# Issuing the final output writes from ScalarE's queue instead of SyncE's, in an eight-core transformer-and-experts kernel

## The chip, the cores and the metric

The kernel runs on all 8 cores of one Trainium2 chip. There is one program for all cores. Core c works on batch row c // 2 and on one half, c % 2, of its 4096 tokens. The cores exchange nothing. The metric is the device time of the slowest core in microseconds (us).

## The reference, cut to what matters

The input x has 4 rows of 4096 tokens of width 1024. The output is x after two residual blocks:

```python
x = x + attn_block(layernorm(x))   # gated scan over the tokens, attention with 8 heads,
                                   # FFN of 4096, fusing matmul, layernorm
x = x + ffn_block(layernorm(x))

def ffn_block(x):
    scores = softmax(x @ gate_w + gate_b)
    weights, indices = top_k(scores, 2)            # of 8 routed experts
    routed_all = swiglu(x, rw1, rb1, rw2, rb2, rw3, rb3)
    routed = sum(weights * routed_all[indices])
    shared = swiglu(x, sw1, sb1, sw2, sb2, sw3, sb3).mean(axis=0)   # 2 shared experts
    return shared + routed
# swiglu: (silu(x @ w1 + b1) * (x @ w2 + b2)) @ w3 + b3, w1 and w2 1024 x 2048, w3 2048 x 1024
```

## The kernel before, in words

The code is one long list of operations. `Prog.add` records each with the keys that it reads and writes. `_schedule` works out which semaphores it must wait for, and `emit` gives every engine its own operations in the order in which they were recorded. So each engine, and each DMA queue that is issued from an engine, works through its list strictly in order. An operation that waits holds up everything behind it on its engine.

A DMA may be issued from SyncE ("sync", SP in the profile), GpSimd ("gpsimd", POOL) or ScalarE ("scalar", ACT). Each of the three has a number of semaphores, called slots (`N_SLOTS`): 12 for sync, 12 for gpsimd, 4 for scalar. The k-th DMA of a queue takes slot k modulo that number, and before it is issued its engine waits until the DMA that used the slot before has landed. Before the change nothing in the program is issued from ScalarE.

All DMAs that go through the helper `dma` have line 307 in the profile. The tile names tell them apart.

The change is in the last stage, "p5", the experts. It begins at about 4878 us of the span and lasts to its end. A core has 2048 tokens there and treats them in two halves of 1024 (`for th in range(2)`). Both halves use the same buffers. For a half:

- SP loads the normalized tokens, transposed, into y2h (y2hs, 128 partitions x 8 x 1024, bf16) with eight DMAs of 256 KB, from y2T_d. The four of tokens 0 to 511 must have landed before a matmul on those, the other four before one on tokens 512 to 1023. y2h may be overwritten when the last matmul that reads it is done. Then SP loads acc (accs, 4096 KB, f32), the running sum, from out1_d. acc is first read after the first expert's first part.
- For each of ten experts (8 routed, 2 shared): the first part runs over 16 column blocks (mcg) and two groups of 512 tokens (tg). Eight matmuls at L1605 into psA (w1, y2h), eight at L1618 into psB (w2, y2h), then ScalarE's silu of psA into s1b (L1631), then VectorE's product with psB into glub (L1640). psA and psB have two halves each that take turns, so TensorE can be two groups (32 matmuls) ahead of ScalarE and VectorE, and no more. During the first expert of a half, eight small gate computations lie between (L1508, L1523 and some VectorE operations).
- The second part of the expert reads glub and w3e and no longer y2h: 16 times 16 matmuls at L1688 into ps5a or ps5b, each 16 followed by VectorE's addition into acc (L1700, for the shared experts L1712).
- The weights w1e, w2e (two buffers each) and w3e (one buffer) are loaded by GpSimd with a cast to bf16. w3e of an expert is loaded as soon as the w3 matmuls of the expert before are done.
- At the end of a half, eight DMAs of 512 KB write acc to out. They wait for VectorE's last addition.

After the second half comes a barrier on SP that waits for everything.

Of the kernel before, what the change touches and what calls it, by code (L numbers as in the profile page):

```python
# [173 lines left out]
def build_nc():  # L174
# [30 lines left out]
    out_h = nc.dram_tensor("out", [T, D], F32, kind="ExternalOutput")  # L205
# [20 lines left out]
    with st0:  # L226
# [79 lines left out]
        def dma(queue, dst_ap, src_ap, reads, writes, tag=""):  # L306
            A(queue, lambda e, d=dst_ap, s=src_ap: e.dma_start(out=d, in_=s),
              reads=list(reads), writes=list(writes), dma=True, tag=tag)
# [162 lines left out]
        def A(engine, fn, reads=(), writes=(), dma=False, tag=""):  # L471
            idx = _A_raw(engine, fn, reads=reads, writes=writes, dma=dma,
                         tag=tag)
            if scan_state["inpump"] or tag in ("scmm", "sctanh", "ascb"):
                return idx
            if engine == "tensor":
                scan_state["credit"] += TOP_COST.get(tag, 150)
            elif (engine in ("vector", "scalar")
                  and scan_state["target"] <= 600.0):
                scan_state["credit"] += VS_COST.get(tag, 260)  # L480
            else:
                return idx
            if scan_state["credit"] >= scan_state["target"]:
                scan_state["inpump"] = True
                n = min(int(scan_state["credit"] // scan_state["target"]), 2)
                scan_state["credit"] -= n * scan_state["target"]
                pump_scan(n)
                scan_state["inpump"] = False
            return idx
# [1005 lines left out]
        for th in range(2):  # L1495
# [65 lines left out]
            for ex in range(10):  # L1561
# [90 lines left out]
                for i8 in range(8):  # L1652
# [31 lines left out]
                    for hf in range(2):  # L1684
# [11 lines left out]
                        gi = th * 8 + i8  # L1696
# [23 lines left out]
                              tag="accs")  # L1720
            for i8 in range(8):
                gi = th * 8 + i8
                dma("sync", out_h.ap()[gi * 128:(gi + 1) * 128, :],
                    acc[:, i8 * 1024:(i8 + 1) * 1024],
                    ["acc"], [f"outd{gi}"], tag="outw")
        tap_copy("wts", wts[:], ["wts"])
# [96 lines left out]
```

How the kernel before makes its waits and increments, by code:

```python
            def body(eng):  # L157
                for op in ops:
                    for dim, c in sorted(op["waits"].items(), key=str):
                        mult = 16 if isinstance(dim, tuple) else 1
                        eng.wait_ge(sems[dim], c * mult)
                    inst = op["fn"](eng)
                    if op["dma"]:
                        inst.then_inc(sems[op["slot"]], 16)
                    elif op["carrier"]:
                        inst.then_inc(sems[op["engine"]], 1)
```

## Time and profile before

| What | us |
|---|---|
| median of the two runs shown | 8885.01 |
| the two runs | 8806.94 and 8963.09 |
| the profiled execution, its time | 8424.54 |
| its span, slowest core (core 0) | 8422.9 |
| spans of the eight cores | 8386.8 to 8422.9 |
| last stage, from the first y2h load to the end (core 0) | 4878.0 to 8422.9 |

The span goes from the first to the last instruction of a core; 1.6 us of the execution's own time lie around it. The profiled execution is 382 and 538 us shorter than the two runs. All positions and durations in this document are those of the profiled execution. Every position is in us from the start of the span, and the core is core 0 where none is named.

### The profile page before, as it was taken

How to read it: one execution, taken by the hardware profiler on the slowest of the kernel's cores; microseconds unless marked ns; L12 is line 12 of the kernel's file. 1: busy time of each engine (PE TensorE's matmuls, PEld its weight loads, DVE VectorE, ACT ScalarE, POOL GpSimd, SP SyncE). 2: the span in 40 equal slices, each digit the busy share in tenths (PEclk: the TensorE clock that was granted, in tenths of full speed). 3: DMA queues.
4: the chain of work that ended last, by engine and by line, in shares of the span. 5: the costliest groups of instructions: out<-in, count | busy, mean ns of one | idle time of the engine just before them, and what ended most of it. 6: DMA issues, size and time to landing. Idle time of an engine off the chain costs nothing.

```text
span 8422.9 us, 93929 instructions; the slowest of 8 cores (8386.8 to 8422.9 us)
## 1 busy us (share of the span) xinstructions
PE 6139.9 (73%) x30507; PEld 2707.9 (32%) x31048; DVE 2325.7 (28%) x4334; ACT 2537.5 (30%) x6186; POOL 233.6 (3%) x277
## 2 busy tenths in 40 slices
PE   3446747567475568568323369999999789999999
PEld 1213314233141122122111133444444334444444
DVE  3332131221313344344342422222222222222221
ACT  4546547465463333233231121111111111111111
POOL 0000000000000000000000000000000000000000
PEclk7667768777686669779556689999999899999999
DMA  2120110201103223322113263354445534535543
GB/s 62 46 63 8 43 48 21 67 10 43 43 22 82 73 53 47 63 40 43 52 50 79 80 123 60 63 88 79 72 68 83 110 60 72 79 63 88 78 73 60
DMA packets 464020, 517.13 MB, mean 61 GB/s; under 512 B 111784, under 2 KB 382376, under 8 KB 463554
## 3 DMA queue, kind: packets, MB, share of 16 engines
q0 software_dynamic: 251680, 304.25, 23.1%
q1 hardware_dynamic: 211874, 206.84, 8.0%
q8 instruction: 271, 4.44, 0.2%
q14 instruction: 195, 1.60, 0.1%
HBM read 756.56 MB, written 54.53 MB: 96 GB/s over the span
## 4 chain that ended last, share of the span: by engine, by line
PE 67%; ACT 9%; DVE 9%; issue 7%; DMA 5%; SPq 1%; DVEq 0%; ACTq 0%; POOLq 0%
PE psA L1605 13%; PE psB L1618 13%; PE ps5a L1688 7%; PE ps5b L1688 7%; ACT halls L522 4%; PE psS L518 4%; DVE ascs L497 2%; ACT expbs L903 2%; PE psA L1226 2%; PE psB L1226 2%; PE ps5b L1198 2%; PE psA L888 1%; PE ps5a L1198 1%; PE ps5a L919 1%; DMA xb<-x_own 1%
## 5 line engine op out<-in xcount | busy, mean ns | idle before, releaser
L522 ACT ACTIVATE halls<-psS,btTs 16x1 bf16<-16x1 f32 x4096 | 1029.1, 251 | 2119.3 <-PE psS L518 2111.6
L518 PE MATMUL psS<-halls,ascs 16*16 16x1 bf16 x4095 | 662.3, 162 | 1267.3 <-ACT halls L522 1090.0
L1605 PE MATMUL psA<-y2hs,w1es 128*128 128x512 bf16 x5011 | 1204.1, 381 | 87.7 <-DMA y2hs<-y2T_d 52.9
L1618 PE MATMUL psB<-y2hs,w2es 128*128 128x512 bf16 x5022 | 1203.0, 380 | 8.5 <-DMA w2es<-rw 3.3
L518 PEld LDWEIGHTS psS<-halls,ascs 16*16 16x16 bf16 x4095 | 334.1, 82 | 2381.6 <-issue 2341.6
L1631 ACT ACTIVATE s1bs<-psA,rb1cs 128x512 bf16<-128x512 f32 x512 | 351.8, 687 | 2353.3 <-PE psA L1605 2283.7
L1640 DVE SCALAR_TENSOR_TENSOR glubs<-psB,rb2cs,s1bs 128x512 bf16<-128x512 f32 x512 | 384.4, 751 | 1408.4 <-PE psB L1618 1355.1
L1605 PEld LDWEIGHTS psA<-y2hs,w1es 128*128 128x128 bf16 x5120 | 500.1, 98 | 686.0 <-issue 87.9
L1618 PEld LDWEIGHTS psB<-y2hs,w2es 128*128 128x128 bf16 x5120 | 500.8, 98 | 610.4 <-issue 7.4
L1688 PE MATMUL ps5a<-w3es,glubs 128*128 128x512 bf16 x2508 | 611.6, 397 | 25.2 <-DVE glubs L1640 21.6
L1688 PE MATMUL ps5b<-w3es,glubs 128*128 128x512 bf16 x2508 | 574.7, 380 | 2.7
L1688 PEld LDWEIGHTS ps5a<-w3es,glubs 128*128 128x128 bf16 x2560 | 256.9, 101 | 358.9 <-issue 86.5
L1688 PEld LDWEIGHTS ps5b<-w3es,glubs 128*128 128x128 bf16 x2560 | 250.3, 98 | 302.2
L919 PE MATMUL ps5a<-vsbs,expbs 128*128 128x129 bf16 x2048 | 302.9, 234 | 18.5 <-ACT expbs L903 9.3
L919 PE MATMUL ps5b<-vsbs,expbs 128*128 128x129 bf16 x2048 | 301.4, 233 | 0.0
L903 ACT ACTIVATE expbs<-psA,negms 128x1024 bf16<-128x1024 f32 x256 | 279.4, 1092 | 53.4 <-PE psA L888 53.3
L903 ACT ACTIVATE expbs<-psB,negms 128x1024 bf16<-128x1024 f32 x256 | 279.0, 1090 | 1.6 <-PE psB L888 1.4
L1631 ACT ACTIVATE s1bs<-psA,sb1cs 128x512 bf16<-128x512 f32 x128 | 87.9, 687 | 580.5 <-PE psA L1605 568.3
L919 PEld LDWEIGHTS ps5a<-vsbs,expbs 128*128 128x128 bf16 x2048 | 179.2, 103 | 113.2 <-issue 51.0
L1700 DVE SCALAR_TENSOR_TENSOR accs<-ps5a,wtss,accs 128x512 f32<-128x512 f32 x128 | 96.1, 751 | 404.1 <-PE ps5a L1688 395.0
L576 ACT ACTIVATE xnbb<-ytg,cln1b,cln1g 128x512 bf16<-128x512 bf16 x256 | 200.7, 797 | 20.3 <-DMA ytg<-ytT_d 20.3
L497 DVE TENSOR_SCALAR ascs<-dltTs,A_fs 16x256 bf16<-16x256 bf16 x256 | 192.3, 751 | 26.4 <-DVE ascs L497 0.9
(278 smaller groups left out, 5332.5 us busy)
## 6 DMA issues: line engine op xcount, KB each, us to landing
w1es<-rw POOLq DMA_DIRECT2D x64, 1024.0 KB, 9.4
w2es<-rw POOLq DMA_DIRECT2D x64, 1024.0 KB, 12.8
w3es<-rw POOLq DMA_DIRECT2D x16, 4096.0 KB, 29.0
ytg<-ytT_d SPq DMA_DIRECT2D x48, 512.0 KB, 3.4
xb<-x_own SPq DMA_DIRECT2D x48, 512.0 KB, 4.1
ytg<-ytT_d SPq DMA_DIRECT2D x20, 1024.0 KB, 5.4
ytg2b<-ytT_d SPq DMA_DIRECT2D x20, 1024.0 KB, 5.5
xbigs<-x_full SPq DMA_DIRECT2D x32, 512.0 KB, 7.2
```

Of the source, the lines that this page charges most:

```text
L497: e.tensor_scalar_mul(ring[:].rearrange("p (t j) -> p t j", j=16)[:, :, j], dltT[:, gsl], A_f[:, j:j + 1]),
L518: A("tensor", lambda e, ring=ring, off=off, hp=hprev: e.matmul(psS[0:16, 0:1], ring[:, off:off + 16], hp, start=True, stop=True), reads=[r ...
L522: A("scalar", lambda e, t=t: e.activation(hall[:, t:t + 1], psS[0:16, 0:1], AF.Tanh, bias=btT[:, t:t + 1]), reads=[PSC, f"btT{t // 512}"], ...
L903: e.activation(expb[ek][:], pse[:], AF.Exp, bias=negm[:, h:h + 1]),
L919: e.matmul(cps[:, co:co + 129], expb[ek][:, u * 512 + qs * 128: u * 512 + (qs + 1) * 128], vsb[:, skc * 258 + hl * 129: skc * 258 + (hl + ...
L1198: e.matmul(pse[:, 0:512], w1c[fb][:, c * 512 + mc * 128: c * 512 + (mc + 1) * 128], xn2T[:, c * 1024 + tg * 512: c * 1024 + (tg + 1) * 512 ...
L1226: e.matmul(pse[:, po:po + 512], h1b[fb][:, mc * 1024 + i8 * 128: mc * 1024 + (i8 + 1) * 128], w2c[fb][:, mc * 1024 + half * 512: mc * 1024 ...
L1605: e.matmul(psA[:, po:po + 512], w1e[wb][:, c * 512 + mc * 128: c * 512 + (mc + 1) * 128], y2h[:, c * 1024 + tg * 512: c * 1024 + (tg + 1) ...
L1618: e.matmul(psB[:, po:po + 512], w2e[wb][:, c * 512 + mc * 128: c * 512 + (mc + 1) * 128], y2h[:, c * 1024 + tg * 512: c * 1024 + (tg + 1) ...
L1631: e.activation(s1b[:, tg * 512:(tg + 1) * 512], psA[:, po:po + 512], AF.Silu, bias=b_[:, eidx * 16 + mcg: eidx * 16 + mcg + 1]),
L1640: e.scalar_tensor_tensor(glub[:, mcg * 1024 + tg * 512: mcg * 1024 + (tg + 1) * 512], psB[:, po:po + 512], b_[:, eidx * 16 + mcg:eidx * 16 ...
L1688: e.matmul(pse[:, 0:512], glub[:, c * 1024 + i8 * 128: c * 1024 + (i8 + 1) * 128], w3e[:, c * 1024 + hf * 512: c * 1024 + (hf + 1) * 512], ...
```

## The change

The eight writes of acc to out, of each half, are issued from ScalarE's queue and no longer from SyncE's. Nothing else is edited.

```diff
             for i8 in range(8):
                 gi = th * 8 + i8
-                dma("sync", out_h.ap()[gi * 128:(gi + 1) * 128, :],
+                dma("scalar", out_h.ap()[gi * 128:(gi + 1) * 128, :],
                     acc[:, i8 * 1024:(i8 + 1) * 1024],
                     ["acc"], [f"outd{gi}"], tag="outw")
```

What stands on SP's queue from the start of the last stage to the end, before the change. A number behind x is a repetition; ds_sync_3 is slot 3 of the sync queue, ds_scalar_0 slot 0 of the scalar queue, and `accs<-out_d` is the load of acc from out1_d:

```order
L307 DMA y2hs<-y2T_d 128x8x128 [waits sem_vector]
L307 DMA y2hs<-y2T_d 128x8x128 x7
L307 DMA accs<-out_d 128x8x1024
L307 DMA out<-accs 128x1024 [waits sem_vector]
L307 DMA out<-accs 128x1024 x7
L307 DMA y2hs<-y2T_d 128x8x128 x4
L307 DMA y2hs<-y2T_d 128x8x128 [waits ds_sync_3]
L307 DMA y2hs<-y2T_d 128x8x128 [waits ds_sync_4]
L307 DMA y2hs<-y2T_d 128x8x128 [waits ds_sync_5]
L307 DMA y2hs<-y2T_d 128x8x128 [waits ds_sync_6]
L307 DMA accs<-out_d 128x8x1024 [waits ds_sync_10,ds_sync_7,ds_sync_8,ds_sync_9]
```

The same place on SP's queue after the change:

```order
L307 DMA y2hs<-y2T_d 128x8x128 [waits sem_vector]
L307 DMA y2hs<-y2T_d 128x8x128 x7
L307 DMA accs<-out_d 128x8x1024
L307 DMA y2hs<-y2T_d 128x8x128 [waits sem_tensor,ds_sync_6]
L307 DMA y2hs<-y2T_d 128x8x128 x3
L307 DMA y2hs<-y2T_d 128x8x128 [waits sem_tensor]
L307 DMA y2hs<-y2T_d 128x8x128 x3
L307 DMA accs<-out_d 128x8x1024 [waits sem_vector,ds_scalar_0,ds_scalar_1,ds_scalar_2,ds_scalar_3]
```

The second half's y2h loads had the output writes, with their wait for VectorE, ahead of them. They now stand directly behind the first half's load of acc and wait for TensorE's matmuls on the old y2h. The load of acc waits for the scalar slots.

ScalarE's queue between the halves, after the change (the silu of the last shared expert, the writes, then the silu and the gate of the second half). Before, the same rows stood there without the five of `out<-accs`:

```order
L1631 ACTIVATE s1bs<-psA,sb1cs 128x512 [waits sem_scalar,sem_tensor,sem_vector] x64
L307 DMA out<-accs 128x1024 [waits sem_vector]
L307 DMA out<-accs 128x1024 x3
L307 DMA out<-accs 128x1024 [waits ds_scalar_0]
L307 DMA out<-accs 128x1024 [waits ds_scalar_1]
L307 DMA out<-accs 128x1024 [waits ds_scalar_2]
L307 DMA out<-accs 128x1024 [waits ds_scalar_3]
L1631 ACTIVATE s1bs<-psA,rb1cs 128x512 [waits sem_tensor]
L1631 ACTIVATE s1bs<-psA,rb1cs 128x512 [waits sem_scalar,sem_tensor,sem_vector]
L1523 ACTIVATE pr8s,stc<-ps5a,sta 128x8 [waits sem_tensor,sem_vector]
```

The eight writes stand ahead of the second half's first silu. The fifth to the eighth each wait until one of the first four has landed.

## Rows read from the trace of the kernel before

**Rows 1.** Cores: span and mean granted TensorE clock of each.
```profile
core 0: 8422.9 us, clock 0.822
core 1: 8416.6 us, clock 0.825
core 3: 8422.8 us, clock 0.824
core 7: 8386.8 us, clock 0.827
```

**Rows 2.** Windows, core 0: end of last first part, w3 part, gap, second half.
```profile
6567.00:6582.00 15.00, 14.64 (x67) 6.44 (x67) 3.08 (x5) 3.08 (x5) 0.87 (x1) 1.00 0.00 1
6582.00:6639.00 57.00, 55.15 (x251) 24.97 (x256) 11.53 (x17) 0.00 (x0) 0.87 (x1) 1.00 0.24 38
6639.00:6686.00 47.00, 0.56 (x2) 0.29 (x3) 0.21 (x1) 0.00 (x0) 1.14 (x1) 0.53 0.95 208
6686.00:6740.00 54.00, 53.48 (x287) 25.26 (x291) 20.10 (x69) 27.60 (x39) 1.75 (x2) 0.96 0.51 131
```

**Rows 3.** Timeline around the halves' border: start, us, engine, line, operation [idle before <-releaser].
```profile
6579.86 1.89 PE L1618 MATMUL psB<-y2hs,w2es 128*128 128x512 bf16 x8
...
6634.72 3.62 PE L1688 MATMUL ps5b<-w3es,glubs 128*128 128x512 bf16 x16
...
6638.52 0.69 DVE L1712 SCALAR_TENSOR_TENSOR accs<-ps5b,accs 128x512 f32<-128x512 f32 x1 [2.76 <-PE ps5b L1688]
6639.10 1.14 POOL L307 DMA_DIRECT2D w3es<-rw  x1 [55.92 <-PE ps5b L1688]
6639.28 6.06 SPq L307 DMA_DIRECT2D out<-accs  x8
6645.38 41.09 SPq L307 DMA_DIRECT2D y2hs<-y2T_d  x8
6685.44 3.57 PE L1605 MATMUL psA<-y2hs,w1es 128*128 128x512 bf16 x8 [47.10 <-DMA y2hs<-y2T_d]
...
6689.17 0.69 ACT L1631 ACTIVATE s1bs<-psA,rb1cs 128x512 bf16<-128x512 f32 x1 [108.31 <-PE psA L1605]
...
6691.06 1.89 PE L1605 MATMUL psA<-y2hs,w1es 128*128 128x512 bf16 x8
```

**Rows 4.** Waits of PE on y2h, cores 1 and 3: total, times, longest.
```profile
PE psA L1605 <- DMA y2hs<-y2T_d: 51.5, 2, 49.5
PE psA L1605 <- DMA y2hs<-y2T_d: 42.8, 1, 42.8
```

**Rows 5.** DMA issues in 6560 to 6720: count, KB each, median us to landing.
```profile
w3es<-rw POOLq DMA_DIRECT2D x1, 4096.0 KB, 41.7
out<-accs SPq DMA_DIRECT2D x8, 512.0 KB, 15.3
accs<-out_d SPq DMA_DIRECT2D x1, 4096.0 KB, 14.7
w2es<-rw POOLq DMA_DIRECT2D x2, 1024.0 KB, 12.5
```

**Rows 6.** The first half's y2h loads (timeline) and the issues of 4870 to 4930.
```profile
4877.95 17.61 SPq L307 DMA_DIRECT2D y2hs<-y2T_d  x8
...
w3es<-rw POOLq DMA_DIRECT2D x1, 4096.0 KB, 70.2
...
y2hs<-y2T_d SPq DMA_DIRECT2D x8, 256.0 KB, 6.4
```

**Rows 7.** The fourth output write of the first half, alone: issue and landing.
```profile
L307 SPq DMA_DIRECT2D out<-accs x1: 1597/1597/1597, 6641.0 to 6641.0; - x1
...
DMA to landing us min/median/max: 14.7/14.7/14.7
```

**Rows 8.** Chain that ended last, second half: groups of matmuls at full rate.
```profile
6696.80 1.73 PE psB L1618 x8
6698.52 1.73 PE psA L1605 x8
```

**Rows 9.** The end: last writes in the timeline, their landings by tile.
```profile
8410.45 7.89 SPq L307 DMA_DIRECT2D out<-accs  x8
...
DMA to landing us min/median/max: 2.8/5.1/5.4
```

## The prediction

> **What bounds the kernel now.** I read the cores first, then the windows around the place of the edit, then the timeline there, and last the DMA issues. The spans of the slowest cores, 0 and 3, are 8422.9 and 8422.8 us and the quickest has 8386.8 [rows 1]. In the last stage TensorE is the bound: in 57 us of w3 matmuls it is busy for 55.15, at a granted clock of 1.00 [rows 2]. There is one hole in it, between the two halves. In the window 6639 to 6686 PE is busy for 0.56 us of 47, the clock is 0.53, and the DMA engines are busy for 0.95 of the time with 208 GB/s [rows 2]. The timeline names the reason: PE's last w3 matmul ends at 6634.72 + 3.62 = 6638.34, its next matmul starts at 6685.44, and the 47.10 us between end with the y2h load [rows 3]. The other cores have such a wait too, 49.5 and 42.8 us on cores 1 and 3 [rows 4].
>
> Why is the load late? Its buffer had been free for a long time: the last matmuls that read y2h begin at 6579.86 and last 1.89 us, to 6581.8 [rows 3]. But SP takes its queue in order, and ahead of the loads stand the output writes, which wait for VectorE's last addition, 6638.52 + 0.69 = 6639.21. So SP issues the writes from 6639.28 to 6645.3, and only then the y2h loads, in 41.09 us, amid 4 MB of writes and the w3e load [rows 3, 5]. The reader is to see that a 2 MB load that could run under 56 us of matmuls runs in the open.
>
> **The change, part by part.**
>
> *The y2h loads move forward.* They now wait for TensorE's last read of y2h, so they start at about 6578 to 6582. PE asks for them at 6638.34, which leaves 56.5 us. In the first half the eight issues took 17.61 us and a load landed 6.4 us (median) after its issue, beside the loads of w1e, w2e and w3e [rows 6]; that makes some 24 us, landed by 6606. Even the 41.09 us of the crowded place, plus 6.4, end at 6629.4 [rows 3, 6]. What runs beside them now is a w1e and a w2e load, landing in 12.5 us [rows 5], not needed until four column blocks into the next expert. I count the load as hidden in full: the gap of 47.1 us goes. With it goes the slow restart: the first 16 matmuls after the gap take from 6685.44 to 6691.06, 5.62 us [rows 3], where two full-rate groups of 8 take 3.46 [rows 8]. That is 2.2 us. Removed: 49.3 us.
>
> *The writes block ScalarE.* What is late next is the silu. ScalarE must issue all eight writes before the second half's first silu, and the fifth to the eighth wait for the landing of the first four. Nothing in this trace is issued from ScalarE, so I take SP's rows. The fourth write was issued at 6641.0 and landed 14.7 us later, at 6655.7 [rows 7]. The eighth can go out then; with 0.7 us for its issue (6.06 / 8 is 0.76 [rows 3]) and 0.69 for the silu [rows 3], psA's first half is free at 6657.1. PE meanwhile does the four groups that it may be ahead, 4 x 1.73 = 6.9 us [rows 8], and a gate of about 0.4, from 6638.34 to 6645.6. New stall: 11.5 us. Behind the writes on ScalarE are queued the silu and the gate's exponential; for the silu wait VectorE's product and PE's third group; nobody else is held. The clock may fall in that stall too. The row of the 47 us gap says 2.2 us, no row excludes 0; I take 2.2. The bounds of the stall: writes as quick as those at the end, 5.4 us at most [rows 9], free psA at 6641.0 + 5.4 + 1.4 = 6647.8, stall 2.2 us; writes as slow as the w3e load beside them, 41.7 us [rows 5], psA free at 6684.1, stall 38.5. I take 11.5, since the fourth write ran in the same place beside the same w3e load.
>
> *The load of acc* now waits for the writes' landing, at some 6665 rather than 6686. It lands 14.7 us later [rows 5] and is first needed after a whole first part of an expert, over 100 us on. Nothing.
>
> *The last eight writes.* Nothing but the barrier stands behind them. On SP their issue takes 7.89 us, and they land in 2.8 to 5.4 us [rows 9]. With four slots the rate is at most four per 5.4 us, 1.35 us each, against 7.89 / 8 = 0.99. For the four that wait that is about 1 us more. The bounds are 0 (the issues are already paced by the transfers) and 8 (two rounds fully apart).
>
> Sum: -49.3 + 11.5 + 2.2 + 1 = -34.6 us. The profiled execution has 8424.5 us (8422.9 in its span, 1.6 around it), so 8389.9, a ratio of 0.9959. By the bounds: -49.3 + 2.2 = -47.1 at the best, and -49.3 + 38.5 + 2.2 + 8 = -0.6 at the worst. The two runs shown are 382 and 538 us longer than the profiled execution, and no row tells why. What the change removes and adds is a wait at one place, so I carry the ratio to their median: 8885.0 x 0.9959 = 8848.
>
> The gap's own rows show 47.10 us of idle and the clock at 0.53, the level of 1.2 GHz, in that window [rows 2, 3]. The Trainium skill ("TensorE: Matmul & The Clock Gate", Part 1) says that an idle TensorE falls back to half rate, which speaks for the 2.2 us after the new stall; with the clock kept the sum would be -36.8.
>
> **The rivals.**
>
> 1. *Only issue time is saved.* The writes and the loads share the 16 DMA engines, so that moving them to another queue relieves SP of the 6.06 us of eight issues and of no more: 8424.5 - 6.1 = 8418.4, carried 8879. For it: the gap runs at 208 GB/s with the DMA engines at 0.95 [rows 2]. Against it: at 6582 to 6639 the share is 0.24 [rows 2], so the loads move into a place with room. The Trainium skill has this as a rule ("DMA: Bandwidth & Descriptors", "Issuing engines are not separate DMA queues"): concurrent issue from several engines saves only the sequencer's time. The trace agrees on the shared engines and disagrees on the worth, because what SP lost was not issue time but a wait of 56 us ahead of independent work.
>
> 2. *ScalarE's writes land at once.* If four outstanding writes beside w3e land in 5.4 us, the stall is 2.2 and the clock stays: 8424.5 - 47.1 = 8377.4, carried 8835. For it: fewer writes are in flight at a time and no y2h load is among them. Against: the w3e load alone keeps the DMA engines busy.
>
> 3. *ScalarE's block is longer than the gap was (slower).* The place is the first four writes, beside the w3e load. If they land as late as the first half's w3e, 70.2 us [rows 6], psA is free at 6641.0 + 70.2 + 1.4 = 6712.6, a stall of 67.0: -49.3 + 67.0 + 2.2 + 1 = +20.9, 8445.4, carried 8907. It decides from a landing of about 49 us on. For it: a scalar queue of its own might get a small share beside w3e; against: the first eight writes landed within 28 us together with all else [rows 5].
>
> 4. *The change does nothing*, because the y2h loads still come late for some wait that I don't see (slot 6 of SP must have landed): 8424.5, less the 6.1 of issue and with 11.5 more for ScalarE hidden in the gap. Against: the slot's last user is a load of the first half.
>
> **How the numbers follow.** The forecast 0.64, rival 1 0.10, rival 2 0.09, rival 3 0.05, rival 4 0.03; 0.09 is left for what comes from outside these cases. All of them lie within 2% (178 us) of before, and 2% is about what a measurement of this kernel can tell from no change. The 0.09 is for the spread: the two runs differ by 156 us, 1.8%, and the profiled execution is 5.2% under their median, so two sets of few runs can differ by more than 2% by themselves. I give 0.06 of it to faster, since the change itself goes that way, and 0.03 to slower. The mechanism alone spans 8835 to 8907. The range must also hold the runs' own spread: 8806.9 to 8963.1 times 0.9959 is 8771 to 8926, and a median over two executions of which one is like the profiled is (8390 + 8848) / 2 = 8619. So 8600 to 8950.
>
> **What would show each step.** Right: PE's wait for y2h at L1605 between the halves is gone; SP issues y2h from about 6580; in its place PE waits some 12 us for the silu (L1631) after four groups, and ScalarE shows eight DMA issues over about 17 us; the w3e load lands no later than 42 us; the last writes end within 2 us of before; the slowest span is 30 to 38 us shorter. Wrong: a wait for y2h of more than 5 us (rival 1 or 4), a stall for ScalarE under 4 or over 40 us (rivals 2 and 3), a tail longer by more than 3 us, or matmuls beside the early y2h loads that take longer than 1.73 us per eight.

## The result and the profile after

The ratio of the changed kernel to the kernel before is 0.9958, with a 95% interval of 0.9944 to 0.9973: faster by some 35 us, well inside the 2% that was called "same". In some executions of either kernel, the two shown with the kernel before among them, the cores of one die or of both ran at a lower granted clock and took some per cent longer, so the ratios are taken between executions without that, and the profiles are read on cores without it.

The prediction's ratio was 0.9959. Its absolute time, 8848, was not right. The kernel before, run 11 times now, has a median of 8438.9 us, and that times 0.9958 is 8403, below the range of 8600 to 8950. The changed kernel's own median over 12 runs is 8670.9, which tells little beside its lowest of 8384.7 (the kernel before: 8422.9). Those of its executions that the ratio uses took 8384.7 to 8409.5.

The profiled execution took 8409.5 us. All numbers of the changed kernel are of core 0 unless said.

Cores of the changed kernel (span, granted clock):

```profile
core 0: 8407.9 us, clock 0.823
core 2: 8356.5 us, clock 0.826
core 3: 8381.6 us, clock 0.827
```

The timeline of the changed kernel around the border of the two halves (start, us, engine, line, operation, [idle before <- releaser]):

```profile
6597.47 17.73 SPq L307 DMA_DIRECT2D y2hs<-y2T_d  x8
...
6598.90 1.89 PE L1618 MATMUL psB<-y2hs,w2es 128*128 128x512 bf16 x8
...
6653.77 3.62 PE L1688 MATMUL ps5b<-w3es,glubs 128*128 128x512 bf16 x16
6657.22 1.89 PE L1605 MATMUL psA<-y2hs,w1es 128*128 128x512 bf16 x8
...
6658.33 16.09 ACTq L307 DMA_DIRECT2D out<-accs  x8
6674.52 0.69 ACT L1631 ACTIVATE s1bs<-psA,rb1cs 128x512 bf16<-128x512 f32 x1 [74.61 <-DMA out<-accs]
6675.35 3.27 PE L1605 MATMUL psA<-y2hs,w1es 128*128 128x512 bf16 x8 [10.77 <-ACT s1bs L1631]
...
6678.46 1.89 PE L1618 MATMUL psB<-y2hs,w2es 128*128 128x512 bf16 x8
```

Against [rows 3]: SP issues the y2h loads at 6597.5, when TensorE is in its last group on the old y2h, and in 17.73 us instead of 41.09. The gap of 47.1 us is gone; TensorE goes from w3 to the next psA without a pause. A new wait stands a little later: ScalarE issues its eight writes over 16.09 us, its first silu comes behind them, and TensorE idles for 10.77 us before its third group.

The landings of those eight writes, by tile (smallest, median, largest), and in one view of DMA issues from 6590 to 6700 the loads beside them:

```profile
DMA to landing us min/median/max: 3.4/12.0/14.9
```

```profile
w3es<-rw POOLq DMA_DIRECT2D x1, 4096.0 KB, 49.4
out<-accs ACTq DMA_DIRECT2D x8, 512.0 KB, 12.0
accs<-out_d SPq DMA_DIRECT2D x1, 4096.0 KB, 28.1
y2hs<-y2T_d SPq DMA_DIRECT2D x8, 256.0 KB, 9.4
```

**One stretch to measure by.** The span of a core moves by 20 us or more between executions in stages that the change does not touch: core 0 came to the border at 6657.4 here and at 6638.3 before, which is why the profiled executions differ by 15 us only. I therefore compare the stretch from the end of the last w3 matmul of the first half to the end of the span. Before it is 8422.9 - 6638.3 = 1784.6 us [rows 3], after it is 8407.9 - 6657.4 = 1750.5: 34.1 us less. On the cores of the profile before it is 1780.8 to 1791.5, on those after it is 1747.1 to 1751.7.

Where it went, from starts of matmuls counted from the beginning of the stretch, before and after: first psA 47.1 and 0; first w3 matmul of the second half 167.3 and 130.1, 37.2 earlier; first psA of the second expert 267.1 and 233.0, 34.1 earlier; end 1784.6 and 1750.5, 34.1 earlier. So on this core 3.1 us are given back in one place, the w3 part of the half's first expert. The windows of that part, and of the two parts of the second expert behind it, before the change:

```profile
6805.60:6905.40 99.80, 80.45 (x271) 30.57 (x276) 24.07 (x44) 0.00 (x0) 0.00 (x0) 0.79 0.10 16
6905.40:7017.30 111.90, 110.20 (x504) 49.98 (x513) 24.77 (x33) 21.98 (x32) 7.89 (x9) 1.00 0.61 94
7017.30:7072.50 55.20, 54.94 (x251) 25.01 (x257) 11.26 (x15) 0.00 (x0) 0.25 (x1) 1.00 0.25 39
```

and the same part after it:

```profile
6787.50:6890.40 102.90, 83.58 (x272) 31.39 (x277) 24.05 (x44) 0.00 (x0) 0.00 (x0) 0.77 0.09 15
```

In both kernels this part has the matmuls of an ordinary w3 part and the small ones of the biases besides. It takes 99.8 and 102.9 us where an ordinary one takes 55.2, at a granted clock of 0.79 and 0.77 where the others have 1.00.

The 3.1 us are not shown to come from the change. On the eight cores the part takes 99.8 to 104.2 us before and 99.9 to 104.0 after, on average 102.5 and 102.7. What differs between core 0 and the others is the wait that went: 47.1 us on core 0, 44.0 on average. The new wait is 9.8 us on average, and the stretch is 34.1 us shorter on average too.

### The profile page after: what moved, and what is told of

Its sections match the earlier page's. It is cut to its first block, busy times and chain, and to the rows that moved or that the text cites. A ratio compares the mean times of both kernels' runs of the same rounds, so it can differ in the third digit from the quotient of the medians.

```text
span 8407.9 us, 93956 instructions; the slowest of 8 cores (8356.5 to 8407.9 us)
## 1 busy us (share of the span) xinstructions
PE 6140.1 (73%) x30507; PEld 2707.3 (32%) x31048; DVE 2325.6 (28%) x4334; ACT 2538.0 (30%) x6186; POOL 233.6 (3%) x277
## 4 chain that ended last, share of the span: by engine, by line
PE 67%; ACT 9%; DVE 9%; issue 7%; DMA 6%; SPq 1%; DVEq 0%; ACTq 0%; POOLq 0%
PE psA L1605 13%; PE psB L1618 13%; PE ps5a L1688 7%; PE ps5b L1688 7%; ACT halls L522 4%; PE psS L518 4%; DVE ascs L497 2%; ACT expbs L903 2%; PE psA L1226 2%; PE psB L1226 2%; PE ps5b L1198 2%; PE psA L888 2%; PE ps5a L919 1%; PE ps5a L1198 1%; DMA xb<-x_own 1%
## 5 line engine op out<-in xcount | busy, mean ns | idle before, releaser
L1688 PE MATMUL ps5a<-w3es,glubs 128*128 128x512 bf16 x2508 | 611.9, 397 | 25.1 <-DVE glubs L1640 21.6
```

Of the source, the lines that this page charges most:

```text
L1688: e.matmul(pse[:, 0:512], glub[:, c * 1024 + i8 * 128: c * 1024 + (i8 + 1) * 128], w3e[:, c * 1024 + hf * 512: c * 1024 + (hf + 1) * 512], ...
```

## The experiments

In each, "wait" is TensorE's wait at the border and "stretch" is the one defined above. "Tail" is the time from the end of VectorE's last addition to the end of the span, of one core. Early loads and the second half's writes on SyncE are each read on the four cores of one die. One slot and early loads with late w3e are read on the four cores (0, 1, 4 and 5) whose granted clock is 1.00 in the later experts of the stretch. The runs with the second half's writes on SyncE, with late w3e and the first one with early writes were made on a second chip; early writes, run on both, have the same stretch on both.

| kernel | wait of TensorE | stretch | tail behind VectorE's last addition |
|---|---|---|---|
| before | 41.4 to 49.5, y2h | 1780.8 to 1791.5 | 12.5 |
| the change, first profile | 9.1 to 10.8, silu | 1747.1 to 1751.7 | 12.6 (13.3 and 13.8 on two cores) |
| the change, again | 9.1 to 12.0, silu | 1747.1 to 1753.8 | 12.6 |
| eight slots | 0.9 to 1.9, silu; later w1e, w2e | 1747.0 to 1750.5 on six cores | 12.5 |
| one slot | 30.9 to 35.2, silu | 1777.6 to 1787.8 on four cores | 22.6 |
| writes on GpSimd | 25.1 to 30.5, w1e; 9.6 to 14.4, w2e | 1776.1 to 1786.6 | 14.4 |
| second half's writes on SyncE | 9.0 to 11.2, silu | 1746.6 to 1753.5 | 12.1 |
| late w3e | 2.6 to 3.8, silu | 1743.7 on six cores | 12.6 |
| early loads, all on SyncE | none; later w1e, w2e | 1746.7 to 1750.2 | 12.3 |
| early loads, late w3e | none | 1739.9 to 1740.0 | 12.3 |
| early loads, early writes (two runs) | none | 1730.7 to 1730.9 | 3.1 |

**Does ScalarE's block come from the four slots?**

```diff
-N_SLOTS = {"sync": 12, "gpsimd": 12, "scalar": 4}
+N_SLOTS = {"sync": 12, "gpsimd": 12, "scalar": 8}
```

> The change with eight semaphore slots for ScalarE's queue instead of four, so that no write waits for another's landing. Measured by TensorE's wait for ScalarE at L1605 between the halves (10.8 us with four slots) and by the stretch from TensorE's last w3 matmul of the first half to the end of the span (1784.6 us before the change, 1750.5 after it). Theory (the slot wait holds ScalarE): eight issues take 6 to 7 us, the wait falls to 0 to 2 us, the clock does not fall, the stretch is 1737 to 1740. Rival (the transfers themselves, beside the w3e load, hold ScalarE's queue, whatever the slots): the wait stays at 8 to 12 us and the stretch at 1749 to 1752.

ScalarE's queue, TensorE's waits and the weight loads of GpSimd, core 0 of this kernel:

```profile
6633.63 1.14 POOL L307 DMA_DIRECT2D w3es<-rw  x1 [55.92 <-PE psA L1605]
6633.81 6.24 ACTq L307 DMA_DIRECT2D out<-accs  x8
6640.98 1.89 PE L1605 MATMUL psA<-y2hs,w1es 128*128 128x512 bf16 x8 [0.92 <-ACT s1bs L1631]
6661.55 0.88 POOL L307 DMA_DIRECT2D w1es<-rw  x1 [26.78 <-PE psB L1618]
6663.35 0.88 POOL L307 DMA_DIRECT2D w2es<-rw  x1 [0.93 <-PE psA L1605]
...
6693.17 1.89 PE L1605 MATMUL psA<-y2hs,w1es 128*128 128x512 bf16 x8 [1.02 <-DMA w1es<-rw]
6698.24 0.59 PE L1618 MATMUL psB<-y2hs,w2es 128*128 128x512 bf16 x1 [3.18 <-DMA w2es<-rw]
```

The wait fell as the theory of the slots has it, from 10.8 to 0.9 us, with the issues done in 6.24. But the stretch is 1747.0, not the 1737 to 1740 expected (ratio 0.9949, 0.9906 to 0.9991, which does not separate it from the change). The time is not kept, it is spent 60 us later: with the third w1e and w2e loads issued 28 us after w3e, TensorE now arrives before they do. Two cores, 6 and 7, had 1768.9 and 1775.4. Their first expert takes as long as that of the others; the difference lies in the last expert, where the granted clock is 0.87 from 8186 to 8353 and 1.00 on core 0.

The same knob turned the other way, one slot instead of four:

```diff
-N_SLOTS = {"sync": 12, "gpsimd": 12, "scalar": 4}
+N_SLOTS = {"sync": 12, "gpsimd": 12, "scalar": 1}
```

> The change with one slot for ScalarE's queue: each write waits for the landing of the one before. Theory (slot wait): seven landings of 3.4 to 6 us in a row hold ScalarE for 24 to 42 us, TensorE's wait between the halves is 18 to 37 us with one slow restart, and the tail grows by 8 to 15 us: stretch 1766 to 1792. Rival (the slots do not matter): wait 8 to 12, stretch 1749 to 1752.

Core 4 of this kernel, border and end:

```profile
6684.19 36.22 ACTq L307 DMA_DIRECT2D out<-accs  x8
...
6721.34 3.44 PE L1605 MATMUL psA<-y2hs,w1es 128*128 128x512 bf16 x8 [30.91 <-ACT s1bs L1631]
...
8438.30 19.41 ACTq L307 DMA_DIRECT2D out<-accs  x8
```

The eight issues last 36.22 us and TensorE waits 30.91. At the end the same eight last 19.41 instead of 7.9 us and the tail is 22.6. Stretch 1777.6: nearly the whole gain is gone. The wait for slots is the term, in the size foretold (18 to 37 us, stretch 1766 to 1792).

**Is it the w3e load beside the writes that makes them land late?** The change, with this load moved for one expert (the diff is cut to what matters; `load_w3` holds the `dma` call that was there):

```diff
-                dma("gpsimd", w3e[...], wsrc3[...], ["w3e"], ["w3e"], tag="w3l")
+                late = th == 1 and ex == 0
+                if not late:
+                    load_w3()
...
+                    if late and hc == 2:
+                        load_w3()          # behind the third w1e and w2e loads
```

> The change, with the second half's first w3e load issued after the third w1e and w2e loads instead of at the border, so that ScalarE's writes have the DMA engines to themselves. Theory (the landing beside the w3e load sets ScalarE's block): the first four writes land in 3 to 6 us, ScalarE's eight issues take 7 to 10 us, and TensorE's wait for the silu falls from 10.8 to 1 to 5 us; stretch 1740 to 1746. Rival (a write from ScalarE takes 12 to 15 us to land whatever runs beside it): wait 8 to 12, stretch 1749 to 1752.

Core 4 of this kernel, its issues (6600 to 6680) and timeline:

```profile
out<-accs ACTq DMA_DIRECT2D x8, 512.0 KB, 4.9
```

```profile
6602.87 7.97 ACTq L307 DMA_DIRECT2D out<-accs  x8
...
6611.77 2.90 PE L1611 MATMUL psA<-y2hs,w1es 128*128 128x512 bf16 x8 [2.65 <-ACT s1bs L1637]
```

The writes land in 4.9 us instead of 12.0, TensorE waits 2.65 us, and the stretch is 1743.7 on six cores. No wait for w1e or w2e follows. Cores 0 and 1 have 1771.9: their first expert takes as long as that of the others, and from 7860 to 8060, far behind the edit, core 0 has a granted clock of 0.88 where core 4 has 1.00. The ratio is 0.9961 (0.9928 to 0.9995), too wide to rank it.

**Is a second queue needed at all?** The kernel before, everything on SyncE, with the second half's loads recorded ahead of the writes:

```diff
+            if th == 0:
+                load_y2h(1)
             for i8 in range(8):
                 gi = th * 8 + i8
                 dma("sync", out_h.ap()[gi * 128:(gi + 1) * 128, :],
```

> The kernel before, all writes on SyncE, but the second half's y2h loads are recorded ahead of the first half's output writes. Theory (what cost 47 us was the order on one in-order queue): the wait for y2h is gone with no second queue, ScalarE is never held, the stretch from the last w3 matmul of the first half to the end is 1735 to 1738, that is 12 to 15 us better than the change. Rival (a second queue is what helps, since the loads and the writes shared a ring): a wait for y2h of 10 us or more stays, and the stretch is 1750 or more.

SP's queue and TensorE's first waits in the second half, core 7 of this kernel:

```profile
6578.02 16.05 SPq L307 DMA_DIRECT2D y2hs<-y2T_d  x8
6638.87 6.46 SPq L307 DMA_DIRECT2D out<-accs  x8
...
6697.65 1.89 PE L1607 MATMUL psA<-y2hs,w1es 128*128 128x512 bf16 x8 [1.42 <-DMA w1es<-rw]
6702.71 3.21 PE L1620 MATMUL psB<-y2hs,w2es 128*128 128x512 bf16 x8 [3.17 <-DMA w2es<-rw]
```

There is no wait for y2h and none for ScalarE, on a single queue. That refutes the rival that a second queue is what helps. Yet the stretch is 1746.8 and not 1735 to 1738, and the ratio 0.9961 (0.9938 to 0.9983) is no better than the change's. The same two waits as with eight slots appear.

The next kernel adds the late w3e load to it:

> Early y2h loads, all on SyncE, and the second half's first w3e load issued behind the third w1e and w2e loads. With early loads alone the stretch was 1746.8 us on most cores, not the 1735 to 1738 that was expected, with new waits of TensorE for w1e (1.4 to 4.7 us) and w2e (2.4 to 3.7 us) some 60 us into the second half. Theory (those two loads stand behind the 4096 KB w3e load on GpSimd's queue, which shares the DMA engines with 4 MB of writes): both waits are gone, and the stretch is 1738 to 1742. Rival (the load of acc or the writes themselves delay w1e and w2e): the waits stay at 2 us or more and the stretch at 1745 or more.

Core 0 of this kernel, issues of 6720 to 6820:

```profile
out<-accs SPq DMA_DIRECT2D x8, 512.0 KB, 4.9
accs<-out_d SPq DMA_DIRECT2D x1, 4096.0 KB, 12.9
w3es<-rw POOLq DMA_DIRECT2D x1, 4096.0 KB, 39.7
w1es<-rw POOLq DMA_DIRECT2D x3, 1024.0 KB, 9.4
```

Both waits are gone and the stretch is 1740.0 on four cores. So the third w1e and w2e were late because w3e ran ahead of them and beside the writes. Whether the order on GpSimd's queue or the shared DMA engines did it, these runs do not separate. With early loads this explains the 6.8 us between 1746.8 and 1740.0. With eight slots the same two waits stand, but w3e was not moved there.

**Does any other queue do as well?** The writes on GpSimd, `dma("gpsimd", out_h...)`:

> The writes on GpSimd's queue, ahead of the next half's first weight loads. Theory (whatever stands behind a waiting write on its queue pays): the first w1e load is issued only after VectorE's last addition and lands behind 4 MB of writes, so TensorE waits 20 to 40 us at L1605, now for w1e, with the y2h loads hidden and ScalarE free; stretch 1758 to 1780. Rival (any queue other than the loads' own will do): no wait over 3 us, stretch 1735 to 1740.

GpSimd's queue and TensorE's waits, core 0 of this kernel:

```profile
6618.66 4.26 POOL L307 DMA_DIRECT2D out<-accs  x8 [111.76 <-DVE accs L1712]
6622.92 0.91 POOL L307 DMA_DIRECT2D w1es<-rw  x1
...
6642.45 3.57 PE L1605 MATMUL psA<-y2hs,w1es 128*128 128x512 bf16 x8 [25.28 <-DMA w1es<-rw]
...
6660.43 3.57 PE L1618 MATMUL psB<-y2hs,w2es 128*128 128x512 bf16 x8 [14.41 <-DMA w2es<-rw]
```

Here w1e is issued at 6622.9, some 60 us later than it could be, and TensorE waits 25.28 us for it and 14.41 for w2e. I had expected the first only; with both the stretch is 1786.4, above the 1758 to 1780 expected and no better than before (its two lowest times are 8421.8 and 8425.5). The wait moves to whatever stands behind the writes.

**What do four slots cost at the end?** Only the second half's writes back on SyncE, `dma("scalar" if th == 0 else "sync", out_h...)`:

> The first half's writes on ScalarE, the second half's on SyncE. It isolates the tail. Theory (four slots cost about 1 us at the end, as the issues are paced by the transfers anyway): from VectorE's last addition to the end of the span is the same within 1.5 us as with the change (13.3 us minus the rounding), and the stretch is 1749 to 1751. Rival (four slots make two rounds at the end): the tail is 3 to 8 us shorter on SyncE.

Core 0 of this kernel:

```profile
8345.39 7.90 SPq L307 DMA_DIRECT2D out<-accs  x8
```

The tail is 12.1 us against 12.6 on ScalarE's queue: 0.5 us. That is not the price of four slots: with eight slots, still on ScalarE's queue, the tail is 12.5 to 12.6 on all cores. (The "13.3 us" in the expectation was the largest tail but one among the cores of the first profile; core 0 has 12.6.)

**A version that beats both.** Early loads, and each write right behind the last addition into its eighth of acc, all on SyncE. Each eighth has a key of its own (`accb0` to `accb7`), which the second half's load of acc waits for:

```diff
-                              reads=[pk, "acc"], writes=["acc", pk],
+                              reads=[pk, "acc"],
+                              writes=["acc", pk, f"accb{i8}"],
...
+                    if ex == 9:
+                        if th == 0 and i8 == 0:
+                            load_y2h(1)
+                        dma("sync", out_h.ap()[gi * 128:(gi + 1) * 128, :],
+                            acc[:, i8 * 1024:(i8 + 1) * 1024],
+                            [f"accb{i8}"], [f"outd{gi}"], tag="outw")
```

> All on SyncE: the second half's y2h loads ahead of the writes, and each 512 KB write right behind the last addition into its own eighth of acc, during the last expert's w3 matmuls, instead of all eight at the end. Theory: the wait for y2h and for ScalarE are gone (as in the run with early loads alone), and at the end only the last write is outstanding: VectorE's last addition to the end of the span 4 to 5 us instead of 12.5; stretch 1727 to 1731. Rival (the writes beside the w3 matmuls and the y2h loads slow these down, or the loads land late): a wait for y2h of more than 3 us, or a stretch of 1735 or more.

SP's queue of this kernel, at the border and at the end, and the window where the gap had been, core 0:

```profile
6572.99 17.10 SPq L307 DMA_DIRECT2D y2hs<-y2T_d  x8
6590.19 44.04 SPq L307 DMA_DIRECT2D out<-accs  x8
...
8312.36 48.61 SPq L307 DMA_DIRECT2D out<-accs  x8
```

```profile
6633.00:6680.00 47.00, 46.63 (x257) 22.36 (x261) 18.27 (x62) 25.45 (x36) 2.89 (x3) 1.00 1.01 216
```

TensorE is busy for 46.63 of 47 us with a clock of 1.00, where [rows 2] have 0.56 and 0.53. The writes trickle out under the w3 matmuls, one in 7 us, and land in 2.8 us (median); the third w1e and w2e are in time even with w3e where it was. The tail is 3.1 us. The stretch is 1730.8 on all eight cores, 53.8 less than before on core 0, and the profiled execution took 8365.3 us. The 9.2 us by which it beats early loads with late w3e (1740.0) are the tail, 3.1 instead of 12.3; at the border the two are alike. A second run of the same kernel, beside the change:

> The kernel with early loads and early writes, a second time, for its ratio to the kernel before. From the traces: stretch 1730.8 against 1784.6, so 53.8 us of 8425 less, a ratio of 0.9936, interval within 0.991 to 0.996. Rival (part of the stretch's gain is given back elsewhere in the span): 0.9955 or more.

It has the same 1730.7 to 1730.9 on all cores and a ratio of 0.9943 (0.9893 to 0.9994). Its three best times, 8371.0, 8372.5 and 8374.9, lie 53 to 55 us below the kernel before's lowest three of that session (8424.0, 8427.0, 8429.4), as the traces say. The interval is wide because a fourth run, 8441.0, is in it, and it does not exclude the rival's 0.9955.

> The change itself, beside the kernel with early writes on the same chip. Theory: stretch 1747 to 1752, ratio 0.9959 with a spread of 0.001. Rival (the 34 us of the first profile were chance): a stretch that differs by more than 5 us on cores with an undisturbed clock, or a ratio above 0.998.

The change again: 1750.5 on five cores, 1747.1 on two and 1753.8 on one, wait 9.1 to 12.0. The 34 us were no chance. Only one of its seven executions, 8392.9, could count for a ratio, so no second ratio came of it.

## Why the prediction was right in the difference and wrong in the time

- **The gap goes** (47.1 us, and 2.2 for its slow restart): right. The profile after has no wait for y2h on any core at the border, and early loads on the old queue do the same, so the cause was order. The issues take 17.7 us beside w1e and w2e and a load lands 9.4 us after its issue, some 27 us in all; 24 was the estimate, of 56.5 available.
- **ScalarE's block, 11.5 us**: measured 10.77, and 9.1 to 12.0 over sixteen cores. One slot (30.9) and eight (0.9) show that the slots set it, the late w3e (2.65) that the landing beside w3e does. The sign "w3e lands no later than 42 us" was missed: it took 49.4 us on core 0 and 45.9 to 52.1 over the eight cores, and nobody waited for it. (Rival 3's "28 us" for the first eight writes is in none of the rows shown; in the trace the last of them is issued at 6644.6 and they land 3.1 to 22.8 us after their issue.)
- **Restart of the clock after it, 2.2 us**: about 1.4; the first eight matmuls took from 6675.35 to 6678.46, 3.1 us where 1.73 is full rate, and the next eight were quick.
- **The load of acc, nothing**: right; it went out at 6686.1, landed 28.1 us later instead of 14.7, and nobody waited.
- **The tail, 1 us**: 0.1 on core 0 between the two profiles, 0.5 by the run that undoes it. The reason given, four slots, was wrong: eight slots leave the tail at 12.5.
- **Not foreseen**: 3.1 us given back on core 0 in the first expert's w3 part, at a lower granted clock. The terms measured on core 0 are -49.3 + 10.8 + 1.4 + 0.1 + 3.1 = -33.9 against 34.1 in the stretch; the forecast was -34.6. It came that near by luck in part: its errors, 0.7, 0.8 and 0.9 too much in three costs, made up for most of the 3.1 it left out. Seen over the eight cores, the w3 part is hardly longer (0.2 us on average), and the 47.1 us taken from core 0 is 3.1 more than the average wait.
- **The sign "the slowest span is 30 to 38 us shorter"** was missed: it is 15.0 us shorter (8422.9 and 8407.9), since core 0 came 19.1 us later to the border, a delay that arose in stages ahead of the change. The stretch and the ratio show the 34 us.
- **The step that failed** is the last of the sum: "so I carry the ratio to their median: 8885.0 x 0.9959 = 8848", and with it the range from 8600. The two runs shown were taken as the kernel's ordinary time, and the range left out a set of runs like the profiled execution, although the sum had been made in that execution. In the runs beside the change the median of the kernel before is 8438.9, near the profiled 8424.5, and the changed kernel's own execution in the profile took 8409.5, near the 8390 that the trace supported. The rows could not tell which kind of time would prevail: timed again beside the experiments, the same kernel before has medians of 8683.6, 8890.9 and 8939.8. But the two runs lay 156 us apart, while the change's whole mechanism spanned 72, so their median was no firm base, and the range should have reached down to 8390.
- **The rivals.** "Only issue time is saved" fell (the difference was 34 us, not 6). "Writes land at once" fell for the change (12.0 us in the median), and held when w3e was moved away (4.9). "Block longer than the gap" did not come about even with one slot, where the wait was 30.9 to 35.2 us. "The change does nothing" fell.

## What to carry to other kernels

A transfer that waits for the end of a phase must not stand ahead of an independent load on any in-order queue; look at who stands behind it on the new queue before moving it, since here TensorE waited 10.8 us for ScalarE, about 40 in all behind GpSimd, and neither for the load nor for ScalarE when the load was simply recorded first (only some 60 us later for w1e and w2e, 4.6 us). Count the semaphore slots of the queue that takes it over: each write beyond their number can turn a landing time into a stall (0.9, 10.8 and 30.9 us with eight, four and one). And a stall removed where several big transfers meet may come back at the next buffer in line; spreading the transfers under compute gave the shortest stretch (1730.8) where queueing them in one burst gave 1740 to 1750, and its last 9 us came from the end, where nothing runs beside the writes.

## What was not expected of the hardware

- The first expert's w3 part in the second half takes 99.8 to 105.3 us at a granted clock of 0.75 to 0.80 on the cores read, an ordinary one 55.2 at 1.00. In the kernel with early writes, which has no earlier stall at all, it is no shorter:

```profile
6751.20:6855.70 104.50, 85.18 (x272) 31.52 (x277) 23.88 (x44) 0.00 (x0) 0.00 (x0) 0.75 0.09 15
...
6761.62 0.22 PE L1661 MATMUL psT<-identc,wtses 128*10 128x128 bf16 x1 [1.15 <-DVE wtses L1657]
6762.72 0.39 PE L1671 MATMUL psT<-b3alls,wtsTs 10*128 10x512 bf16 x1 [0.88 <-DVE wtsTs L1666]
6764.05 0.58 PE L1671 MATMUL psT<-b3alls,wtsTs 10*128 10x512 bf16 x1 [0.94 <-DVE accs L1678]
```

  TensorE makes short waits for VectorE there, around the small bias matmuls: 21 of them in the kernel before, of 1.2 us at most and 18.8 us in all on core 0. That these waits are what lowers the clock was not tried; it is the next place to look, since up to 49 us lie in it, the bias matmuls included.
- Most stretches with the writes in one burst fall on steps 3.3 to 3.7 us apart (1740.0, 1743.7, 1747.1, 1750.5, 1753.8), also between cores of one execution: a core that waited 10.0 us and one that waited 10.8 ended 3.4 us apart, most of the difference lying in that same w3 part (100.1 and 102.9 us). What sets which step a core takes stays open.
- Equal transfers land at very different times by what runs beside them: eight 512 KB writes take 12.0 us in the median from ScalarE beside w3e, 6.4 from GpSimd, where w3e is issued behind them, and 4.9 from ScalarE or SyncE where w3e comes much later (on the cores shown).
